# First experts: the combine softmax made with slots on partitions, and experts and combination in one program

### What is the reference?

```python
logits = jnp.einsum('bnd,esd->bnes', x, se)
dispatch = jax.nn.softmax(logits, axis=1)                      # over the tokens
combine = jax.nn.softmax(logits.reshape(x.shape[0], x.shape[1], -1), axis=-1)   # over the 1024 slots
slots = jnp.einsum('bnd,bnes->besd', x, dispatch)
gate = jax.nn.gelu(jnp.einsum('besd,edf->besf', slots, Wg) + bg[None, :, None, :], approximate=False)
up = jnp.einsum('besd,edf->besf', slots, Wu) + bu[None, :, None, :]
eout = jnp.einsum('besf,efo->beso', gate * up, Wd) + bd[None, :, None, :]
eout = eout.reshape(eout.shape[0], -1, eout.shape[-1])
return jnp.einsum('bns,bso->bno', combine, eout)
```

### Which lines change?

`dispatch0` also takes, on VectorE and ahead of the row maximum, the elementwise maximum over the 8 slot tiles of a sequence into `mx`; two of eight copies of the turned dispatch go to ScalarE; GpSimd's copy of `xn` goes, and the loops are unrolled. `experts0` turns `mx`, takes each token's maximum, spreads its negative over all partitions with matmuls (`low`), adds it to the kept logits on VectorE between the experts, and takes the exponentials on ScalarE after the last gelu. These are used as they are as the weights of the mixing, whose right side `eout` gets a column of ones that gives the sums; reciprocal and addition follow on VectorE. `combine0` goes. In the second attention the inverse root of the first 12 tiles' variances is made by Newton steps on VectorE (19 small operations), where before ScalarE made a square root and VectorE a reciprocal.

```diff
+        s_vm, s_ta = ph.sem("slot_maxima"), ph.sem("copied_a")
+        BY_ACT = (3, 7)
...
         def mix(i, u):
-            wait(nc.tensor, s_t, i * PER + u + 1)
-            if u % ST == 0:
-                wait(nc.tensor, s_xs, i * 2 + u // ST + 1)
+            copied(nc.tensor, i * PER + u + 1)
             wait(nc.tensor, s_o, i * PER + u - 1)
             for n in range(NB):
-                last = nc.tensor.matmul(SB_[u % 2][:, 0:P], xs[:, u // ST, n, :], DT[:, u % 2, n, :],
+                last = nc.tensor.matmul(SB_[u % 2][:, 0:P], xn[:, (i * 2 + u // ST) * NB + n, :], DT[:, u % 2, n, :],
                                         start=(n == 0), stop=(n == NB - 1))
             last.then_inc(s_m, 1)
+        def slot_max(w):
+            b, k = divmod(w, ST)
+            if k == 1:
+                wait(nc.vector, s_k, w)
+                prior = LT[:, w - 1, :]
+            else:
+                wait(nc.vector, s_vm, b * (ST - 1) + k - 1)
+                prior = mx[:, b * T:(b + 1) * T]
+            nc.vector.tensor_tensor(mx[:, b * T:(b + 1) * T], LG[w % 2][:, :], prior, ALU.max).then_inc(s_vm, 1)
+        def copied(eng, n):
+            by_act = n // ST * len(BY_ACT) + sum(k < n % ST for k in BY_ACT) if n > 0 else 0
+            wait(eng, s_ta, by_act)
+            wait(eng, s_t, n - by_act)
         def neg_max(i, u):
             wait(nc.vector, s_l, i * PER + u + 1)
+            if u % ST:
+                slot_max(i * PER + u)
             wait(nc.vector, s_e, i * PER + u - 1)
             nc.vector.tensor_reduce(nmax[:, u % 2, :], LG[u % 2][:, :], AX.X, ALU.max, negate=True).then_inc(s_mx, 1)
...
+        def copy_turned_a(i, u):
+            if u % ST not in BY_ACT:
+                return
+            wait(nc.scalar, s_T, i * PER + u + 1)
+            wait(nc.scalar, s_m, i * PER + u - 1)
+            nc.scalar.activation(DT[:, u % 2, :, :], TB[u % 2][:, :, :], ACT.Copy).then_inc(s_ta, 1)
         def copy_turned(i, u):
+            if u % ST in BY_ACT:
+                return
...
-                pipeline(pe, [(logits, 0), (turn, L_T), (mix, L_M)], PER, B // 2)
+                unroll(pe, [(logits, 0), (turn, L_T), (mix, L_M)], PER, B // 2)
-                pipeline(v, [(neg_max, 0), (recip, 1), (copy_turned, L_T)], PER, B // 2)
+                unroll(v, [(neg_max, 0), (recip, 1), (copy_turned, L_T)], PER, B // 2)
-                pipeline(a, [(exps, 0), (keep, 0), (slots_out, L_M)], PER, B // 2)
+                unroll(a, [(exps, 0), (keep, 0), (copy_turned_a, L_T), (slots_out, L_M)], PER, B // 2)
-                pipeline(g, [(normalise, 1), (stage_x, 0)], PER, B // 2)
+                unroll(g, [(normalise, 1)], PER, B // 2)
...
+        def turn_max(b):
+            wait(nc.tensor, s_nm, b)
+            for n in range(NB):
+                last = nc.tensor.transpose(MT[:, n * P:(n + 1) * P], mx[:, b * T + n * P:b * T + (n + 1) * P], ident[:, :])
+            last.then_inc(s_mt, 1)
+        def spread_max(b):
+            wait(nc.tensor, s_nm, b + 1)
+            wait(nc.tensor, s_low, b)
+            for n in range(NB):
+                last = nc.tensor.matmul(LOW[:, n * P:(n + 1) * P], nm[:, b, n:n + 1].broadcast_to([P, P]), ident[:, :],
+                                        start=True, stop=True)
+            last.then_inc(s_sp, 1)
+        def mix(t):
+            b, u = divmod(t, NB)
+            if t == 0:
+                wait(nc.tensor, s_o, E0)
+                wait(nc.tensor, s_one, 1)
+                wait(nc.tensor, s_low, B)
+            wait(nc.tensor, s_ex, (b + 1) * ST)
+            wait(nc.tensor, s_ad, t - 1)
+            for k in range(ST):
+                last = nc.tensor.matmul(Y[t % 2][:, 0:D + 1], LT[:, b * ST + k, u * P:(u + 1) * P], eout[:, k, b, :],
+                                        start=(k == 0), stop=(k == ST - 1))
+            last.then_inc(s_y, 1)
+        def keep_max(b):
+            wait(nc.scalar, s_sp, b + 1)
+            nc.scalar.activation(low[:, b * T:(b + 1) * T], LOW[:, :], ACT.Copy).then_inc(s_low, 1)
+        def exps(j):
+            wait(nc.scalar, s_sub, j + 1)
+            nc.scalar.activation(LT[:, j, :], LT[:, j, :], ACT.Exp).then_inc(s_ex, 1)
...
+        def slot_max(b):
+            wait(nc.vector, s_mt, b + 1)
+            nc.vector.tensor_reduce(nm[:, b, :], MT[:, :].rearrange("p (n s) -> p n s", n=NB), AX.X, ALU.max,
+                                    negate=True).then_inc(s_nm, 1)
+        def lower(j):
+            b = j // ST
+            wait(nc.vector, s_low, b + 1)
+            nc.vector.tensor_tensor(LT[:, j, :], LT[:, j, :], low[:, b * T:(b + 1) * T], ALU.add).then_inc(s_sub, 1)
+        def lowered_by(n):
+            return min(NE, max(0, 3 * (n - FIRST + 1) // 2)) if n <= LAST else min(NE, lowered_by(LAST) + 2 * (n - LAST))
+        def add(t):
+            wait(nc.vector, s_y, t + 1)
+            if t == 0:
+                wait(nc.vector, s_xn, NT)
+            nc.vector.reciprocal(rsum[:, t % 4, :], Y[t % 2][:, D:D + 1]).then_inc(s_rc, 1)
+            wait(nc.vector, s_rc, t + 1)
+            x = x_nat[:, t, :]
+            nc.vector.scalar_tensor_tensor(out=x, in0=Y[t % 2][:, 0:D], scalar=rsum[:, t % 4, :], in1=x,
+                                           op0=ALU.mult, op1=ALU.add).then_inc(s_ad, 1)
+        def state(t):
+            wait(nc.vector, s_ad, t + 1)
+            norm.state(t + 1)
+            norm.aggregate(nc.vector, t)
...
-                pipeline(pe, [(gate_up, 0), (down, 1)], R, E0 // R)
+                for n in range(E0 + 1):
+                    if n < E0:
+                        gate_up(n)
+                    if n < B:
+                        turn_max(n)
+                    if 1 <= n <= B:
+                        spread_max(n - 1)
+                    if n:
+                        down(n - 1)
+                for t in range(NT):
+                    mix(t)
...
-                pipeline(a, [(gelu, 0)], R, E0 // R)
+                for n in range(E0):
+                    gelu(n)
+                    if 1 <= n <= B:
+                        keep_max(n - 1)
+                for j in range(NE):
+                    exps(j)
             @block.gpsimd
             def _(g):
                 for t in range(NT):
                     nc.gpsimd.tensor_scalar(x_nat[:, t, :], x_nat[:, t, :], norm.mv[:, t, 0:1], norm.rstd[:, t:t + 1],
-                                            ALU.subtract, ALU.mult)
+                                            ALU.subtract, ALU.mult).then_inc(s_xn, 1)
+                g.wait_ge(s_mt, B)
+                nc.gpsimd.memset(eout[:, :, :, D:D + 1], 1.0).then_inc(s_one, 1)
...
-def combine0(nc, x_nat, LT, eout, ident, norm):
...
+                for n in range(E0 + 1):
+                    if n < E0:
+                        times(n)
+                    if n < B:
+                        slot_max(n)
+                    if n:
+                        out(n - 1)
+                    for j in range(lowered_by(n - 1), lowered_by(n)):
+                        lower(j)
+                for t in range(NT + 1):
+                    for j in range(lowered_by(E0 + t), lowered_by(E0 + t + 1)):
+                        lower(j)
+                    if t < NT:
+                        add(t)
+                    if t:
+                        state(t - 1)
...
         def invert(v, i):
-            v.wait_ge(s_root, i + 1)
-            nc.vector.reciprocal(norm.rstd[:, EARLY[i]], norm.std[:, EARLY[i]]).then_inc(s_rstd, 1)
+            if i:
+                v.wait_ge(s_root, 1)
+                nc.vector.reciprocal(norm.rstd[:, EARLY[1]], norm.std[:, EARLY[1]]).then_inc(s_rstd, 1)
+                return
+            e = EARLY[0]
+            norm.sems["mean_var"].wait(v, e.stop)
+            pick_link(v, nc.vector.tensor_scalar(var[:, :], norm.mv[:, e, 1], EPS, None, ALU.add))
+            pick_link(v, nc.vector.tensor_scalar(guess[:, :].bitcast(I32), var[:, :].bitcast(I32), 1, None,
+                                                 ALU.arith_shift_right))
+            pick_link(v, nc.vector.tensor_scalar(guess[:, :].bitcast(I32), guess[:, :].bitcast(I32), -1.0, float(ROOT_SEED),
+                                                 ALU.mult, ALU.add))
+            for step in range(4):
+                pick_link(v, nc.vector.tensor_tensor(square[:, :], guess[:, :], guess[:, :], ALU.mult))
+                pick_link(v, nc.vector.tensor_tensor(square[:, :], square[:, :], var[:, :], ALU.mult))
+                pick_link(v, nc.vector.tensor_scalar(square[:, :], square[:, :], -0.5, 1.5, ALU.mult, ALU.add))
+                if step < 3:
+                    pick_link(v, nc.vector.tensor_tensor(guess[:, :], guess[:, :], square[:, :], ALU.mult))
+            nc.vector.tensor_tensor(norm.rstd[:, e], guess[:, :], square[:, :], ALU.mult).then_inc(s_rstd, 1)
...
-            slotsT, eout = sb2("slotsT", [P, B, ST * P]), sb2("eout", [P, ST, B, D])
```

(122 more changed lines are left out.)

### Where does the old version spend its time?

How to read it: one execution, slowest core, us unless ns; L and a number is a source line. 1 busy time by engine, 2 the same in 40 slices (tenths; PEclk the granted TensorE clock), 3 DMA queues, 4 the chain that set the end, 5 groups by cost and what they waited for, 6 DMA issues and landing times. The chain is left out here.

```text
span 936.2 us, 25105 instructions
## 1 busy us (share of the span) xinstructions
PE 818.7 (87%) x10306; PEld 558.5 (60%) x10306; DVE 566.3 (60%) x1291; ACT 441.0 (47%) x855; POOL 184.3 (20%) x210
## 2 busy tenths in 40 slices
PE   6889999985699998997797999999999982699975
PEld 5668888875477776996465333434333442476755
DVE  3576666654466455785467788888887227443323
ACT  1434444441577622445364467667666341244431
POOL 1000000000155530000432000000000001577750
PEclk9899999996799999898788599999998575799997
DMA  9000000000300042002000000000000104311115
GB/s 214 10 3 4 4 3 5 4 4 2 96 18 2 1 130 73 1 2 68 0 1 7 2 3 3 3 3 2 3 4 1 35 2 128 97 48 48 49 31 135
DMA packets 40378, 29.22 MB, mean 31 GB/s; under 512 B 11146, under 2 KB 38642, under 8 KB 40046
## 3 DMA queue, kind: packets, MB, share of 16 engines
q1 hardware_dynamic: 34178, 21.37, 8.4%
q0 software_dynamic: 2496, 4.66, 1.9%
q10 hardware_dynamic: 3596, 1.63, 0.7%
HBM read 23.19 MB, written 4.65 MB: 30 GB/s over the span
## 5 line engine op out<-in xcount | busy, mean ns | idle before, releaser
L1553 ACT ACTIVATE a_probs<-a_scoresT 128x1024 f32<-128x1024 f32 x128 | 131.1, 1025 | 98.0 <-PE a_scoresT L1406 98.0
L1480 DVE TENSOR_REDUCE a_negmax<-a_rowscores 128x1 f32<-128x512 f32 x256 | 163.4, 684 | 22.4 <-PE a_rowscores L1386 15.3
L453 PE MATMUL a_proj<-xT,w_qkv 128*64 128x128 f32 x1536 | 106.8, 286 | 9.3 <-DVE a_q L552 6.5
L453 PEld LDWEIGHTS a_proj<-xT,w_qkv 128*64 128x64 f32 x1536 | 85.8, 141 | 19.4 <-DVE a_q L552 7.0
L1406 PE MATMUL a_scoresT<-bias,fold 96*32 96x512 bf16 x1024 | 86.0, 416 | 0.0
L1386 PE MATMUL a_rowscores<-ksT,qsT 24*128 24x512 f32 x256 | 81.8, 538 | 3.7 <-DVE a_negmax L1480 1.2
L1423 PE MATMUL a_outT<-a_probs,a_vz 128*32 128x256 f32 (+1 forms) x896 | 81.0, 441 | 0.3 <-ACT a_probs L1553 0.3
L1397 PE MATMUL a_scoresT<-qsT,ksT 26*128 26x512 f32 x256 | 69.2, 536 | 1.9 <-ACT a_probs L1553 1.9
L585 ACT ACTIVATE a_v<-a_proj,bqkv 128x128 f32<-128x128 f32 x128 | 36.7, 373 | 52.2 <-PE a_proj L453 52.1
L1397 PEld LDWEIGHTS a_scoresT<-qsT,ksT 26*128 26x128 f32 x256 | 25.4, 195 | 50.0 <-issue 46.9
L604 POOL TENSOR_TENSOR a_probs<-a_probs,a_rsum 128x512 f32<-128x512 f32 x16 | 16.4, 1048 | 184.9 <-DVE a_rsum L532 184.9
(11 more groups left out here) (315 smaller groups left out, 1643.7 us busy)
## 6 DMA issues: line engine op xcount, KB each, us to landing
wg<-in_L_ffn_Wg_dram SPq DMA_DIRECT2D x16, 128.0 KB, 2.1
wu<-in_L_ffn_Wu_dram SPq DMA_DIRECT2D x16, 128.0 KB, 2.2
wd<-in_L_ffn_Wd_dram SPq DMA_DIRECT2D x16, 128.0 KB, 2.2
w_qkv<-in_L_attn_w_qkv_dram SPq DMA_DIRECT2D x12, 128.0 KB, 4.2
bias<-in_att_bias_dram SPq DMA_DIRECT2D x1, 1536.0 KB, 8.8
e_wgu<-in_L_ffn_w_gate_dram SPq DMA_DIRECT2D x8, 176.0 KB, 3.2
e_wgu<-in_L_ffn_w_up_dram SPq DMA_DIRECT2D x8, 176.0 KB, 3.2
x_nat<-in_L_attn_x_dram SPq DMA_DIRECT2D x4, 256.0 KB, 3.9
```

The source lines that it names most:

```text
L453: last = nc.tensor.matmul(PJ[f % 2][rows[half], j, :], w[:, c, k // 3 * 4 + j, :], xT[:, t0:t0 + P], start=True, stop=True)
L1480: nc.vector.tensor_reduce(neg[:, n % 2, w // 2, h:h + 1], slot("max", i)[:, :], AX.X, ALU.max, negate=True).then_inc(release("max", i), 1)
L1553: nc.scalar.activation(PR[:, J % 3, 2 * p:2 * p + 2, :], S2[U % 2][:, :, :], ACT.Exp).then_inc(s_e, 1)
```

### What were the times without the change?

| what | time |
|---|---|
| median of three runs | 934.61 us |
| the profiled execution itself | 938.05 us, of which a span of 936.2 us |
| dispatch: first weights at 247.5 us, last slot copy at 322.4 us | about 75 us |
| experts: 322.5 to 372.5 us | 50 us |
| combination: first copy of the logits at 372.8, last output at 434.9 us | about 62 us |
| in the combination: transposes of the logits (TensorE) | 18.1 us |
| in the combination: transposes of the softmax (TensorE) | 17.9 us |
| in the combination: maxima of 128x1024 (VectorE) | 19.5 us |
| in the second attention: two ScalarE table loads around one square root at 714 us | 1.28 us each |

### What was expected?

The prediction took TensorE to bound all three rewritten stages. From 934.6 us it took 26 off for the combination and added 6 for the dispatch and 4 for the experts: about 918 us, range 910 to 926.

### Faster or slower?

The edit saved 3.5% of the run time.

The kernel after takes 902.18 us (median of four runs, 901.93 to 904.40), the kernel before beside it 935.12 us: a ratio of 0.9651, with a 95% interval of 0.9626 to 0.9676. That is 33 us less, where 17 were forecast. On one of the chips used later the kernel before ran on two levels, six runs at 919.3 to 921.1 us and seven at 932.0 to 938.5; everywhere else all its runs lay on the upper one.

The account below looks back on a forecast made before the run.

Parts of the forecast that it names:

- direction: Whole kernel: faster by over 0.2% at chance 0.96, within 0.2% at 0.01, slower at 0.03.
- the Newton steps replace two table loads: Second attention's square root: Newton steps replace two table loads, and nothing was counted for it.
- Combination: 26 us off: Combination: both transposes, their maxima and copies go; about 37 us remain of roughly 63, 26 us saved.
- 3 forecast: Ahead of the mixing: with exponentials and a table load, it begins some 3 us after the experts end.
- The dip of the clock: Start of the mixing: a dip of the clock there may cost 2 us.
- the 1.94: Mixing in the combination: 1.94 us for a token tile, 31.0 us in all before the change.
- Dispatch: 6 us more: Dispatch: VectorE's maximum lengthens the chain, a tile goes from 2.19 to about 2.4 us, plus 6 over 32 tiles.
- Experts: 4 us more: Experts: 6 us of added TensorE work, of which unrolled loops give back perhaps 2, so plus 4 us.
- the 6 us forecast: Experts: transposing and spreading the maxima adds about 1.5 us of TensorE for each of four sequences, 6 us.
- the 2 us that unrolled loops were to give back: Experts: unrolled loops give back perhaps 2 of the 6 us added on TensorE.
- VectorE's additions: Experts: VectorE's additions, 1.5 per expert, fit in its idle half.
- The way that was named for a slower kernel: Dispatch bound by VectorE, 2.9 us a tile (plus 23), and experts' products delayed another 8: about 940 us; slower 0.03.

### Why was the prediction right in direction and wrong in size?

The forecast was 918 us with a range of 910 to 926; measured were 902.18. The direction was right. The step that failed is one sentence: that the Newton steps replace two table loads and count for nothing. What they took away had cost about 18.6 us.

**The main cause: a hole of 1.9 us in TensorE's work.** In the kernel before, a square root of 12 numbers per partition on ScalarE stands amid the exponentials of the second attention. ScalarE loads the table of the root and then that of the exponentials again (1.28 us each, with 0.31 us for the root between), and TensorE, whose next scores wait for a free buffer, stands still for 1.91 us. Soon after, the granted clock falls to half (2.4 to 1.2 GHz): its mean is 0.51 over the 41 us from 720 to 761, in all of which TensorE was busy. The 128 exponentials of the attention spread over 241.1 us; without hole and fall they take 221.2. The proof is the run that only adds: the kernel before with 16 matmuls of zero weights placed where TensorE waits, the root and both loads left as they were. It took 915.98 us against 934.57 on the same chip, 18.6 us less, with the clock at 1.00 to the attention's end. The Newton steps alone, on another chip, gave 916.20 us. So about 18.6 of the measured 31.6 to 33 us came from an operation that was counted as nothing, without a price for the stop that it made on TensorE and for the clock behind that stop.

The Trainium skill, "ScalarE: Activation LUTs", section "Table sets: the hidden batching unit", says that an exponential followed by a square root takes two table loads, since the two lie in different sets; the trace agrees that each change between them takes a load, one ahead of the root and one ahead of the next exponential, of 1283 ns each. The page of the Trainium skill prices such a switch on ScalarE. The Trainium skill, "TensorE: Matmul & The Clock Gate", section "What's actually happening", says that the array's clock is gated by default and that activity releases it; the fall behind the hole agrees with that. That activity alone would soon give the clock back does not hold in this trace: TensorE was busy for 41.00 of 41.00 us at a mean of 0.51.

**The length of the fall differs from run to run.** With the hole and all of the first layer's change (the root put back on ScalarE) the kernel took 907.36 us, and the clock was low for only some 10 us (0.52 over 704 to 714 us). With a root added to the kernel after that nothing reads, three runs took 907.4 to 910.1 us and two 921.0 and 924.0; the profiled one, at 921.0, had the clock at 0.50 from 704 to 744. All three traced kernels with the open hole show the fall, and none of those without it (Newton steps, or hole filled). That the kernel before ran at 919.3 to 921.1 us in six runs on one chip fits a short fall or none. No trace shows those runs, but their mean granted clock is on record: 0.921 to 0.925, against 0.903 to 0.907 in the seven at 932.0 to 938.5 us. What decides between 10 and 41 us stays open. So does what makes a hole bring a fall at all: in the first attention of the kernel after TensorE stood still for 1.84 us up to 210.58 us, and the clock was still at 1.00 nine us later (its timeline, then busy time by stretch):

```profile
210.58 0.37 PE L472 MATMUL a_scores<-a_k,a_q 64*32 64x32 f32 x32 [1.84 <-issue]
```

```profile
210.50:219.50 9.00, 4.14 (x96) 3.90 (x96) 7.84 (x15) 1.26 (x2) 2.05 (x2) 1.00 0.01 2
```

**The first layer: -16 forecast, about -13 measured.** The kernel after took 902.94 us beside 915.98 for the kernel before with the hole filled, so both without open hole and fall. The three terms by the traces:

- *Combination: 26 us off, measured 29.5.* Right in mechanism. With the transposes gone the stage is little more than the mixing. It begins 2.3 us after the experts' last addition (3 forecast). The dip of the clock for which 2 us were allowed there came: the first tile took some 3.2 us (389.62 to 392.84) at a granted clock of 0.60. From then on a tile takes 1.79 us (reciprocal at 418.33, the next at 420.12), less than the 1.94 that I had taken from the mean busy time of a stage in which mixing alternated with transposes.
- *Dispatch: 6 us more, measured 11.3.* Right in mechanism, too small: the maximum ahead of the row maximum lengthens the chain over the normalising to the turn, and TensorE waits. A tile takes 2.49 us where it took 2.19 (2.4 were forecast); over 32 tiles that is 9.6 of the 11.3 us. With the maximum moved behind the copy, the same number of operations, the stage took 79.2 us instead of 86.9 and the kernel 896.09 us.
- *Experts: 4 us more, measured 5.9.* Turning the maxima shows 2.5 us of TensorE and spreading them 4.2, somewhat more than the 6 us forecast, and the 2 us that unrolled loops were to give back are not to be seen: TensorE's busy time in the experts grew by 5.5 us, from 47.16 to 52.63. VectorE's additions fit beside TensorE's work, as forecast (42.07 us busy of 56.00).

The way that was named for a slower kernel, VectorE as the bound of the dispatch at 2.9 us a tile, did not come about.

### What carries over to other kernels?

An operation on a side engine is priced by the hole that it makes in TensorE's work and by the granted clock after the hole, not by its own busy time alone: read the granted clock by stretch behind every stop, since not every stop brings a fall. Where a table switch in the midst of a matmul stage can't be moved, harmless matmuls in the hole may be cheaper than the hole; here 1.9 us of zero-weight work gained 18.6 us. And what is put ahead of an operation on a chain that already ends at TensorE's wait costs there; the same work one tile later took 7.7 us less of the stage, though most of the maxima took longer.

### What did the runs show of the hardware?

- The granted clock stayed at 0.50 to 0.51 for about 40 us although TensorE was busy without a break (41.00 of 41.00 us), and in another kernel's trace came back after some 10 (0.52 over 704 to 714 us, 0.97 over the next 10).
- A VectorE maximum of 128x512 took 0.67 to 0.69 us with one operand in PSUM, and with both in SBUF mostly 1.15 to 1.16 us where GpSimd was normalising (in the run with the maximum moved); the additions with both operands in SBUF took 0.66 to 0.69 us in the kernel after, from 349 us on, when GpSimd's normalising had ended (at 344.7 us). The trace with the maximum moved shows that the two operations delay each other: where GpSimd's multiplication began first, the maximum ended 0.54 to 0.55 us behind its end, and in the four cases where the maximum began first it took 0.67 us, and GpSimd's multiplication 1.41 instead of 1.04:

```profile
257.18 0.67 DVE L799 TENSOR_TENSOR eout<-logitsT,eout 128x512 f32<-128x512 f32 x1
...
257.33 1.41 POOL L856 TENSOR_TENSOR d_dispatch<-d_dispatch,d_rsum 128x512 f32<-128x512 f32 x1 [1.30 <-DVE d_rsum L819]
```
